# Two heads scored in row tiles of 64 in the causal and the latent attention of a fused two-layer kernel

## The diff under test

The queries and keys of a head are read from their own 64 partitions, so that the scores of two heads contract over rows 0 to 63 and 64 to 127 of the array. The keys are kept once, in tiles that hold two heads, and the zeros go. The two heads of a pair write two banks of PSUM, four for two pairs; the masks of both heads follow the scores of both. The turned probabilities move from banks 2 and 3 to banks 6 and 7, and the causal outputs from banks 4 to 7 to banks 4 and 5, with a wait for the copy-out before the outputs of head groups 2 and 3. The self attention of layer 0 keeps its banks and its operands.

```diff
-    k.e_kM = k.k_st[:, :, :].rearrange("p s n -> p (s n)").bitcast(F32).rearrange("p (h q) -> p h q", q=S)
+    k.e_kT = k.k_st[:, :, :].rearrange("p s n -> p (s n)").bitcast(F32)[:, 0:E_T * S].rearrange("p (t q) -> p t q", q=S)
...
     def scores(n):
-        h0, q = a.pairs[n]
+        heads, q = a.pairs[n]
         nk = a.tiles(q) * P
         if n >= 2:
             pe.wait_ge(s["exp"], 2 * (a.base + n - 1))
-        for e in range(2):
-            o = k.ps[:, n % 2, e * S:e * S + nk]
-            last = t.matmul(o, a.q_of(h0 + e, q), a.k_of(h0 + e, nk), start=True, stop=not a.causal)
-            if a.causal:
-                last = t.matmul(o[:, nk - P:nk], k.ident_bf[:, :], k.causal[:, :], start=False, stop=True)
+        for e, h in enumerate(heads):
+            o = a.scores(n)[:, e, 0:nk]
+            last = t.matmul(o, a.q_of(h, q), a.k_of(h, nk), start=True, stop=not a.causal)
+        if a.causal:
+            for e in range(2):
+                last = t.matmul(a.scores(n)[:, e, nk - P:nk], k.ident_bf[:, :], k.causal[:, :], start=False, stop=True)
         last.then_inc(s["S"], 1)
...
         pe.wait_ge(s["PT_copied"], a.base + n + 1)
-        for e in range(2):
+        if ahead_of_values is not None:
+            ahead_of_values(n)
+        for e, h in enumerate(heads):
...
-    causal = Small(k, 2 * E_T, True,
-                   q_of=lambda h, q: k.e_qT[:, h // 2, q * P:(q + 1) * P],
-                   k_of=lambda h, nk: k.e_kM[:, h, 0:nk],
+    by_two = lambda heads: [((h, h + 1), q) for h in range(0, heads, 2) for q in range(QT)]
+    half = lambda h: slice(E_DH * (h % 2), E_DH * (h % 2) + E_DH)
+    two_banks = lambda n: k.ps[:, 2 * (n % 2):2 * (n % 2) + 2, 0:S]
+    turned = lambda n: k.ps[:, 6 + n % 2, :]
+    causal = Small(k, by_two(2 * E_T), True,
+                   q_of=lambda h, q: k.e_qT[half(h), h // 2, q * P:(q + 1) * P],
+                   k_of=lambda h, nk: k.e_kT[half(h), h // 2, 0:nk],
                    v_of=lambda h, c: k.e_v[:, c, h * E_DH:(h + 1) * E_DH],
-                   out_of=lambda h, q, r: k.ps[64 * r:64 * r + 64, 4 + h // 4, (h % 4) * P + q * 64:(h % 4) * P + (q + 1) * 64],
-                   interleave=2)
-    latent = Small(k, F_H, False,
-                   q_of=lambda h, q: k.f_qT[:, h // 2, q * P:(q + 1) * P],
-                   k_of=lambda h, nk: k.e_kM[:, h % 2, 0:nk],
+                   out_of=lambda h, q, r: k.ps[64 * r:64 * r + 64, 4 + h // 4 % 2, (h % 4) * P + q * 64:(h % 4) * P + (q + 1) * 64],
+                   scores=two_banks, turned=turned, interleave=2)
+    latent = Small(k, by_two(F_H), False,
+                   q_of=lambda h, q: k.f_qT[half(h), h // 2, q * P:(q + 1) * P],
+                   k_of=lambda h, nk: k.e_kT[half(h), 0, 0:nk],
                    v_of=lambda h, c: k.f_v[:, c, :],
...
-            for e in range(2):
-                link(g.memset(k.e_kM[(1 - e) * E_DH:(2 - e) * E_DH, :, :].rearrange("p (t e) q -> p t e q", e=2)[:, :, e, :], 0.0))
-
...
-            small_pe(k, pe, causal)
+            def out_bank_read(n):
+                if n in (8, 12):
+                    pe.wait_ge(k.sem("e_oT"), n // 4 - 1)
+
+            small_pe(k, pe, causal, out_bank_read)
...
-                    for e in range(2):
-                        rows = slice(e * E_DH, (e + 1) * E_DH)
-                        ins = sc.activation(k.e_kM[rows, 2 * tile + e, :], k.ps[rows, 4 + n % 4, half * S:(half + 1) * S],
-                                            ACT.Identity, bias=k.e_bqk[rows, 1, tile:tile + 1])
+                    ins = sc.activation(k.e_kT[:, tile, :], k.ps[:, 4 + n % 4, half * S:(half + 1) * S],
+                                        ACT.Identity, bias=k.e_bqk[:, 1, tile:tile + 1])
...
-            for e in range(2):
-                rows = slice(e * E_DH, (e + 1) * E_DH)
-                sc.activation(k.e_kM[rows, e, :], k.ps[rows, 5, 0:S], ACT.Copy).then_inc(k.sem("f_qkv"), 1)
+            sc.activation(k.e_kT[:, 0, :], k.ps[:, 5, 0:S], ACT.Copy).then_inc(k.sem("f_qkv"), 1)
...
-                v.tensor_copy(k.e_oT.rearrange("p (b g) i c -> p b (g i c)", b=4)[:, bank, :], k.ps[:, 4 + bank, :]).then_inc(k.sem("e_oT"), 1)
+                v.tensor_copy(k.e_oT.rearrange("p (b g) i c -> p b (g i c)", b=4)[:, bank, :], k.ps[:, 4 + bank % 2, :]).then_inc(k.sem("e_oT"), 1)
```

More of the change, by code:

```diff
@@ L969, with __init__, edges, small_pe @@
 class Small:
-    def __init__(self, k, heads, causal, q_of, k_of, v_of, out_of, interleave=1):
+    def __init__(self, k, pairs, causal, q_of, k_of, v_of, out_of, scores, turned, interleave=1, joined=False):
         self.causal = causal
-        self.interleave = interleave
+        self.interleave, self.joined = interleave, joined
         self.q_of, self.k_of, self.v_of, self.out_of = q_of, k_of, v_of, out_of
+        self.scores, self.turned = scores, turned
         self.base = k.small_pairs
-        self.pairs = [(h0, q) for h0 in range(0, heads, 2) for q in range(QT)]
+        self.pairs = pairs
         k.small_pairs += len(self.pairs)
+    def edges(self, h, c, tiles):
+        return c == 0 and not (self.joined and h % 2), c == tiles - 1 and not (self.joined and h % 2 == 0)
     def tiles(self, q):
         return q + 1 if self.causal else QT
-def small_pe(k, pe, a):
+def small_pe(k, pe, a, ahead_of_values=None):
     t = k.nc.tensor
@@ L998, in scores @@
             pe.wait_ge(s["exp"], 2 * (a.base + n - 1))
-        for e in range(2):
-            o = k.ps[:, n % 2, e * S:e * S + nk]
-            last = t.matmul(o, a.q_of(h0 + e, q), a.k_of(h0 + e, nk), start=True, stop=not a.causal)
-            if a.causal:
-                last = t.matmul(o[:, nk - P:nk], k.ident_bf[:, :], k.causal[:, :], start=False, stop=True)
+        for e, h in enumerate(heads):
[4 more added lines that the diff above has]
+                last = t.matmul(a.scores(n)[:, e, nk - P:nk], k.ident_bf[:, :], k.causal[:, :], start=False, stop=True)
         last.then_inc(s["S"], 1)
     def turn(n):
-        h0, q = a.pairs[n]
+        q = a.pairs[n][1]
         pe.wait_ge(s["pn"], 2 * (a.base + n + 1))
@@ L1012, in turn @@
             for c in range(a.tiles(q)):
-                last = t.transpose(k.ps[:, 2 + n % 2, (2 * e + c) * P:(2 * e + c + 1) * P],
+                last = t.transpose(a.turned(n)[:, (2 * e + c) * P:(2 * e + c + 1) * P],
                                    k.sp_rows[:, n % 2, e, c * P:(c + 1) * P], k.ident[:, :])
@@ L1023, in values @@
                     cols = k.sp_T[:, n % 2, (2 * e + c) * P:(2 * e + c + 1) * P].rearrange("p (m r) -> p m r", r=a.interleave)
-                    last = t.matmul(a.out_of(h0 + e, q, r), a.v_of(h0 + e, c), cols[:, :, r],
-                                    start=(c == 0), stop=(c == a.tiles(q) - 1))
+                    start, stop = a.edges(h, c, a.tiles(q))
+                    last = t.matmul(a.out_of(h, q, r), a.v_of(h, c), cols[:, :, r], start=start, stop=stop)
         last.then_inc(s["out"], 1)
@@ L1050, in copy_turned @@
         sc.activation(k.sp_T[:, n % 2, :].rearrange("p (e m) -> p e m", e=2)[:, :, 0:nk],
-                      k.ps[:, 2 + n % 2, :].rearrange("p (e m) -> p e m", e=2)[:, :, 0:nk], ACT.Copy).then_inc(s["PT_copied"], 1)
-    for n, (h0, q) in enumerate(a.pairs):
+                      a.turned(n).rearrange("p (e m) -> p e m", e=2)[:, :, 0:nk], ACT.Copy).then_inc(s["PT_copied"], 1)
+    for n, (_, q) in enumerate(a.pairs):
         nk = a.tiles(q) * P
@@ L1058, in small_act @@
         for e in range(2):
-            sc.activation(k.sp_rows[:, n % 2, e, 0:nk], k.ps[:, n % 2, e * S:e * S + nk], ACT.Exp,
+            sc.activation(k.sp_rows[:, n % 2, e, 0:nk], a.scores(n)[:, e, 0:nk], ACT.Exp,
                           bias=k.nmax[:, 2 * n + e:2 * n + e + 1],
@@ L1074, in row_max @@
         dve.wait_ge(s["S"], a.base + n + 1)
-        v.tensor_reduce(k.nmax[:, 2 * n:2 * n + 2], k.ps[:, n % 2, :].rearrange("p (e m) -> p e m", e=2)[:, :, 0:nk],
-                        AX.X, ALU.max, negate=True).then_inc(s["max"], 1)
+        v.tensor_reduce(k.nmax[:, 2 * n:2 * n + 2], a.scores(n)[:, :, 0:nk], AX.X, ALU.max, negate=True).then_inc(s["max"], 1)
     row_max(0)
     row_max(1)
-    for n, (h0, q) in enumerate(a.pairs):
+    for n, (_, q) in enumerate(a.pairs):
         nk = a.tiles(q) * P
@@ L1097, in stage_self0 @@
     vec, sc, t = nc.vector, nc.scalar, nc.tensor
-    att = Small(k, H, False,
+    by_two = lambda heads: [((h, h + 1), q) for h in range(0, heads, 2) for q in range(QT)]
+    one_bank = lambda n: k.ps[:, n % 2, :].rearrange("p (e m) -> p e m", e=2)
+    turned = lambda n: k.ps[:, 2 + n % 2, :]
+    att = Small(k, by_two(H), False,
                 q_of=lambda h, q: k.q_mask[:, h, q * P:(q + 1) * P],
@@ L1101, in stage_self0 @@
                 v_of=lambda h, c: k.v_self[:, c, h, :],
-                out_of=lambda h, q, r: k.ps[32 * (h % 4):32 * (h % 4) + 32, 4 + h // 8, (h // 4 % 2) * S + q * P:(h // 4 % 2) * S + (q + 1) * P])
```

(22 more changed lines are left out.)

## The computation

```python
def _L1_attn_ref(x, Wq, bq, Wk, bk, Wv, bv, proj):          # 16 heads, dh = 64, s = 256
    q = jnp.einsum('bse,hde->bhsd', x, Wq) + bq[None, :, None, :]
    k = jnp.einsum('bse,hde->bhsd', x, Wk) + bk[None, :, None, :]
    v = jnp.einsum('bse,hde->bhsd', x, Wv) + bv[None, :, None, :]
    causal = jnp.triu(jnp.ones((s, s), bool), 1)
    scores = jnp.einsum('bhsd,bhtd->bhst', q, k) / scale
    scores = jnp.where(causal[None, None], -jnp.inf, scores)
    att = jax.nn.softmax(scores, axis=-1) / scale
    z = jnp.einsum('bhst,bhtd->bhsd', att, v)
    z = z.reshape(b, s, h * dh)
    return z @ proj

def _L1_ffn_ref(X, g1, ...):                                # latent part, H = 4, dk = 64
    nx = _rmsnorm(X, g1)
    Q = (nx @ Wq.T).reshape(B, S, H, dk).transpose(0, 2, 1, 3)
    Kc = nx @ Wkc.T
    Vc = nx @ Wvc.T
    scores = jnp.einsum('bhsd,btd->bhst', Q, Kc) * scale
    attn = jax.nn.softmax(scores, axis=-1)
    out = jnp.einsum('bhst,btd->bhsd', attn, Vc)
    ...
```

## Where the time went without the edit

| what | value |
|---|---|
| time, median of 3 (lowest to highest) | 736.33 us (736.12 to 738.92) |
| the profiled execution: its own time, its span | 741.15 us, 739.4 us |
| busy over the span: PE, PEld, DVE, ACT, POOL | 639.5, 386.8, 412.5, 464.8, 70.6 us |
| projections of the causal stage, 608 to 615 us: PE, DVE, ACT busy | 6.67, 2.37, 2.34 us |
| 24 us of the causal stage, 615 to 639 us: PE, DVE, ACT busy | 22.36, 15.93, 14.95 us |
| latent stage, 667 to 679 us: PE, DVE, ACT busy | 9.16, 6.36, 6.15 us |
| granted clock of TensorE, 587 to 679 us | 1.00 |

### Its profile

One profiled execution on the slowest core, in us unless ns is written; L12 is line 12 of the kernel. 1 busy time (PEld: TensorE's weight loads), 2 busy tenths in 40 slices (PEclk: granted clock), 3 DMA queues, 4 the chain that ended last, 5 costly groups with the idle time before them and its releaser, 6 DMA issues. The chain is left out here.

```text
span 739.4 us, 14452 instructions
## 1 busy us (share of the span) xinstructions
PE 639.5 (86%) x4964; PEld 386.8 (52%) x4964; DVE 412.5 (56%) x901; ACT 464.8 (63%) x558; POOL 70.6 (10%) x148
## 2 busy tenths in 40 slices
PE   1698778787888878898769999999999899998998
PEld 0354334444444444476334555555555476675786
DVE  6566451322322224865667989888987225635544
ACT  3889959999999993374034767767766434603100
POOL 3000101000010004000111111111111200000000
PEclk9999979999999999999957999999999999999999
DMA  4786766376343204000431222232221290000000
GB/s 128 213 246 213 225 201 177 116 212 188 116 120 116 74 21 142 15 1 1 184 113 50 83 83 83 74 89 77 82 78 39 84 301 1 2 1 1 0 1 14
DMA packets 52852, 73.40 MB, mean 99 GB/s; under 512 B 11024, under 2 KB 29776, under 8 KB 52816
## 3 DMA queue, kind: packets, MB, share of 16 engines
q1 hardware_dynamic: 52048, 72.20, 32.8%
q10 hardware_dynamic: 768, 0.73, 0.3%
HBM read 58.90 MB, written 12.85 MB: 97 GB/s over the span
## 5 line engine op out<-in xcount | busy, mean ns | idle before, releaser
L1586 DVE TENSOR_REDUCE sb_m_blk<-ps 128x1 f32<-128x512 f32 x256 | 159.6, 683 | 22.8 <-PE ps L1441 21.9
L1392 ACT ACTIVATE sb_probs<-ps 128x1024 f32<-128x1024 f32 x128 | 125.9, 1025 | 52.9 <-PE ps L1471 51.5
L657 ACT ACTIVATE sb_probs<-ps 128x1024 f32<-128x1024 f32 x128 | 124.0, 1016 | 17.4 <-PE ps L703 15.0
L661 ACT ACTIVATE sb_probs<-sb_probs,sb_neg_cap,sb_cap 128x4096 f32<-128x4096 f32 x32 | 121.6, 3801 | 1.1
L720 PE MATMUL ps<-sb_probs,sb_v_st 128*32 128x256 f32 x1024 | 77.4, 400 | 40.8 <-ACT sb_probs L661 38.7
L1441 PE MATMUL ps<-sb_k_st,sb_q_m 96*128 96x512 bf16 x256 | 91.5, 402 | 2.7 <-DVE sb_m_blk L1586 2.0
L703 PE MATMUL ps<-sb_q_st,sb_k_st 112*128 112x256 bf16 x512 | 76.7, 286 | 6.6 <-DMA sb_k_st<-k_parts_l 4.6
L1471 PE MATMUL ps<-sb_q_st,sb_k_st 115*128 115x256 bf16 x512 | 77.7, 275 | 1.4 <-ACT sb_probs L1392 1.4
L703 PEld LDWEIGHTS ps<-sb_q_st,sb_k_st 112*128 112x128 bf16 x512 | 46.2, 101 | 50.8 <-ACT sb_probs L657 23.8
L1487 PE MATMUL ps<-sb_probs,sb_v_st 128*32 128x256 f32 x1024 | 67.7, 385 | 0.2 <-ACT sb_probs L1392 0.2
L720 PEld LDWEIGHTS ps<-sb_probs,sb_v_st 128*32 128x32 f32 x1024 | 24.2, 110 | 69.9 <-ACT sb_probs L661 46.6
(11 more groups left out here) (264 smaller groups left out, 866.5 us busy)
## 6 DMA issues: line engine op xcount, KB each, us to landing
sb_k_st<-k_parts_l SPq DMA_DIRECT2D x223, 64.0 KB, 2.0
sb_k_st<-k_parts_l SPq DMA_DIRECT2D x93, 128.0 KB, 3.2
k_parts_l<-sb_v_proj SPq DMA_DIRECT2D x24, 256.0 KB
k_parts_l<-sb_early SPq DMA_DIRECT2D x48, 128.0 KB
sb_v_proj<-ctxT_blocks SPq DMA_DIRECT2D x8, 512.0 KB, 8.7
sb_early<-ctxT SPq DMA_DIRECT2D x7, 512.0 KB, 3.4
sb_v_rows<-ctx_by_pair SPq DMA_DIRECT2D x7, 512.0 KB, 4.4
sb_k_st<-k_parts_l SPq DMA_DIRECT2D x64, 32.0 KB, 1.7
```

The lines of the kernel that those rows point to most:

```text
L657: a.activation(probs[:, j % 2, 4 * g:4 * g + 4, :], scores_bank(g), ACT.Tanh).then_inc(s["tanh"], 1)
L661: a.activation(probs[:, j % 2], probs[:, j % 2], ACT.Exp, bias=k.neg_cap[:, 0:1], scale=k.cap[:, 0:1]).then_inc(s["exp"], 1)
L1392: sc.activation(probs[:, g], scores_bank(g), ACT.Exp).then_inc(s["exp"], 1)
L1586: v.tensor_reduce(k.m_blk[:, b, q, blk:blk + 1], k.ps[:, m_bank(m_turn_of(idx)), :], AX.X, ALU.max).then_inc(s["m_read"], 1)
```

## Forecast, written ahead of the run

TensorE was taken to bound the causal stage: 4.8 us saved, at most 2.2 back, plus 1.0 in the latent stage, gives 3.6 to 5.8 us, central 4.7. From 736.33 us it forecast 731.8 us, range 729.5 to 735.5.

## Timing with the edit

New time over old: 0.9955, so close to no change.

The changed kernel takes 735.42 us (median of 20; 733.12 to 737.99), the kernel before 738.72 us (median of 20; 735.96 to 742.22). The ratio is 0.9955, 95% interval 0.994 to 0.997: 0.45% faster, 3.3 us (2.2 to 4.4). The 736.33 us ahead of the prediction was the median of three executions that lay low in that spread.

A forecast was written before the change was run, and what follows sets the result against it.

The forecast's parts named there:

- TensorE bounds the causal stage: Causal stage, 615 to 639 us: TensorE busy 22.36 of 24 us; waits run through its scores, masks, turns and values.
- 0.2 or 0.4 us a pair, eight of each, 4.8 us, at most 2.2 back: Causal stage: side-by-side heads save about 0.2 or 0.4 us a pair, 4.8 us in all; shape changes return at most 2.2.
- it isn't cut much further: Causal stage: the gain is hardly limited by other engines, as VectorE and ScalarE have about 9 of 24 us spare.
- a further change of the array's shape, at most 0.14 us a pair: Causal masks: one more shape change per pair, costing at most 16 x 0.14 = 2.2 us.
- the latent stage gives 1.0 us: Latent stage: scores on the chain twice, 1.15 us each, fall to about 0.65, giving 1.0 us.
- The removed memset, the halved key evictions (five fewer, not four) and the moved banks: Removed memset, four fewer key evictions and the turned outputs' banks: claimed to be off the chain of waits.
- The way to the other side: Row tiles run one after the other: nothing saved, 2.2 us of shape changes stay, time 738.5 us.

## Afterwards

### Why the prediction had the direction right and the size too large

The forecast was 731.8 us, 4.5 us under a time before of 736.33 (its own central sum, 4.7, would have given 731.6). Measured were 735.42 us, 3.3 us (2.2 to 4.4) under 738.72. Of the 3.6 us between forecast and measurement, 2.4 are the time before, whose three executions lay low; 1.2 are the gain. A pair, below, is two heads and one query tile; pairs with one and with two key tiles alternate.

**The main cause of the gain is that two heads' scores run side by side in the causal stage.** That stage fell from 33.84 to 30.64 us. With the scores alone put back over all 128 rows it took 33.16 us, so the row tiles give 2.5 us; the masks behind both heads, with the moved banks, give the other 0.7. For two key tiles, both heads' scores take 0.63 us side by side, 1.06 over all 128 rows in the same order, and 0.63 + 0.63 over 64 rows with a mask put between the heads. The Trainium skill, "TensorE: Matmul & The Clock Gate", Part 3, says that multiplies placed in different tiles of the array run concurrently; this trace agrees, with 0.63 us for two heads against 1.26.

**Step "TensorE bounds the causal stage": right.** The chain there still runs through the scores, masks, turns and values, and each fourth pair through VectorE.

**Step "0.2 or 0.4 us a pair, eight of each, 4.8 us, at most 2.2 back": near in its sum, not in its parts.** It gave 2.6 to 4.8 us, and the stage gained 3.2. The pairs with two key tiles gave what was forecast: the whole second head (0.49 us) went, and with the dearer masks scores and masks fell from 1.24 to 0.85 us. The pairs with one key tile gave next to nothing. Three of the eight stand behind VectorE, beside a copy-out, and not on the chain, as the trace before already showed. On the chain their scores and masks fell from 0.82 to 0.64 us, but the turn (the transpose of the probabilities) behind them rose from 0.23 to 0.35. By the times it waits for VectorE's products, which end at 628.27 us where the turn begins at 628.34. So "it isn't cut much further", read from spare time of VectorE and ScalarE (8 and 9 of 24 us), was too simple: spare time on average doesn't mean that a result is there in time. Four pairs took 8.07 us before (636.16 to 644.23) and take 7.26 now (630.34 to 637.60).

**Step "a further change of the array's shape, at most 0.14 us a pair": right in size.** Two masks cost 0.22 us behind row tiles, 0.11 behind full-width scores: 0.1 us a pair. The Trainium skill, "TensorEngine Tiling (Array Packing)", Key Properties, says that a change of tiling mode drains the engine; this difference agrees.

**Step "the latent stage gives 1.0 us": this is the step that failed.** It took 11.82 us in one execution and 11.93 in another, against 11.52 before. Its first scores did fall from 1.15 to 0.73 us; then TensorE waited 1.41 us instead of 0.97 for the first exponentials, and as it went on, in 663, its granted clock went from 1.00 to 0.50, that is from 2.4 to 1.2 GHz, until 666.5. The second scores took 1.22 us and a turn 1.04. Where the clock stayed at 1.00 the stage took 10.72 us, 0.80 under before: the forecast gain was there but for 0.2 us, and the clock took it and 0.3 us more. The prediction had no term for the clock. The clock stayed at 1.00 in both traces with idle multiplies (whose results nobody reads) in that wait, but also in one of three without them, so what makes it fall there is open.

**The sum.** Causal stage -3.2 us, latent stage +0.3 to +0.4. That gives 2.8 us against an execution of before without a fall of its clock at the experts' start (143.99 us from the projections to the end, against 141.12 or 141.23), and 4.5 us against one with such a fall (145.68). The timed 3.3 us lies between. With no fall in either, the gain is 143.99 - 140.02 = 3.97 us (the second is the changed kernel with idle multiplies). How often each kernel has these falls was not counted; single traces show the one at the experts once with and once without in the kernel before.

**The removed memset, the halved key evictions (five fewer, not four) and the moved banks** were called off the chain. For the first two that holds: the projections ahead of the causal stage take 21.73 us in both kernels, and the stretch behind it, with the fifth eviction, 17.87 and 17.88. The moved banks were not tested alone; with them, the masks together and full-width scores the causal stage took 33.16 us, less than before.

**The way to the other side** was said to be row tiles that don't overlap, at 738.5 us. They do overlap. Parting them with masks took 765.57 us, far above that price, mostly because the clock was then at half for 57 us.

### What to carry to other kernels

Where two heads each fill half of the contraction, put them in disjoint halves of the array, and issue them with nothing of full width between: 0.63 us for two heads instead of 1.06 over all rows, at 0.1 us for the change of shape behind them. (They stood in separate banks here; one bank for both was not tried.) Price such a gain on the chain, pair by pair: a stage of 16 pairs had 13 of them on it, and those with one key tile gave almost nothing, as the turn behind them took longer. Then look at the granted clock of the stage that has become emptier: a gain of 0.8 us in a stage of 11.5 us turned into a loss of 0.3 when the clock fell behind a wait of 1.41 us. And before two profiles are subtracted, see whether a fall stands in one of them at a place that the change doesn't touch.

### What the runs showed of the hardware

- A busy TensorE can lose its clock. With 64-row scores one at a time and full-width masks between, it was busy 3.21 of 3.21 us and then ran 57 us at a granted clock of 0.50, busy 56.41 of them (one execution). With the same scores side by side it kept 1.00 through the stage, busy 27.51 of 30.64 us. In these two the busy share of the profile doesn't tell whether the clock holds.
- The same latent stage behind the same wait of 1.41 us lost its clock in two executions (11.82 and 11.93 us) and kept it in a third (10.72 us): such a fall costs 1.1 to 1.2 us there.
- A full-width mask took 0.06 us on the chain behind full-width scores and 0.16 behind scores over 64 rows.
- One fall to half at the experts' first 32 multiplies costs 1.69 us (8.70 against 7.01 on the chain), and the kernel before shows it in one execution and not in the next.
